# The second pair's token block with buffers, banks and semaphores of its own, interleaved with the first pair's

### What does this kernel compute?

```python
def _L0_tok_ref(x, ...):                     # the token block
    h = silu(conv1d(xt, w_compress))         # 128 -> 64 channels, 1 tap
    h = silu(conv1d(h, w_main, padding=1))   # 64 -> 64, 3 taps
    h = conv1d(h, w_expand)                  # 64 -> 128
    y = layer_norm(h + identity)
    ff = gelu(y @ w_ff1.T) @ w_ff2.T         # 128 -> 64 -> 128
    y = layer_norm(ff + y)
    return maximum over 3 neighbouring tokens of y     # 748 tokens are left
h = _L0_tok_ref(x)
h = h + _L0_attn_ref(_layernorm(h))          # q, k, v, decay; 8 heads of 16
h = h + _L0_ffn_ref(_layernorm(h))           # gate, shared and expert feed-forward, top 2 of 4 experts
```

### What was edited?

A new stage E is pair 1's token block with its third norm (the steps up to the normalised n3). Stage A is split into `front` (these steps) and `heads`; the string of A runs through front and heads of pair 0, then heads of pair 1, then front and heads of pairs 2 and 3. The new string alternates E with stage A of pair 0, and after that come most of pair 0's attention steps with no A or E step between them. E has buffers of its own, laid into rooms that are unused at that time (those of scores, experts and attention results), semaphores of its own, and PSUM banks 4 to 7. Pair 1 keeps the wide form of the norms (both sequences in each part), which only pair 0 had. Its x is loaded right behind pair 0's, ahead of the second part of the weights. Some waits are added where a stage of pair 0 first writes a room or bank that E or pair 1's heads still use.

```diff
+def front_steps(p):
+    def norm(name):
+        return [f"{name}_{part}{s}" for part, s in norm_order(p)]
+    return (["compress", "conv", "expand0", "expand1"] + norm("y") + ["ff1", "ff20", "ff21"] + norm("z")
+            + ["pool0", "pool1"] + norm("h"))
+
+HEAD_STEPS = ["q0", "q1", "k0", "k1", "v0", "v1", "k_tm0", "lam", "k_tm1", "cum", "vd"]
 def norm_order(p):
     parts = ("tm", "norm", "cm")
-    if p == 0:
+    if p <= 1:
         return [(part, s) for part in parts for s in range(2)]
     return [(part, s) for s in range(2) for part in parts]
-_COMMON = ("AAAAAAAAAAAAAAAAAAAAAAAAAAAAAAAAAAAAAAABABBABBABABBABBABABBABBABBABBABABABBABBAABBBABAABABABBABA"
-           "ABABABAABAABBABAAAACBABCAABCACCBCACBBCBCACBACBCABCBACBACBBCABBACABCBCBCACBCABACBBCABCBACCACCABCA"
...
+_COMMON = ("AAAAEAAAAEEAEAEEEEAAAEAAEAAEAEAAEAAAAAEAEEAAAEAAEEAEAAAEEEEAAEEBABEBBBBBBBBBBBBBBBBBBBBBBBBBBBBB"
+           "BBBBBBAABAABBABAAAACBACBACABACBBABCBBACBABBCBBCABCBCACCABCBCABCBACCACBCBACBACBCABCABBACBCABCCBCA"
...
+def blocks(front, heads):
+    return itertools.chain(front(0), heads(0), heads(1),
+                           *(part(p) for p in range(2, PAIRS) for part in (front, heads)))
...
+        early = dict(
+            xs=[t[:, :, :].rearrange("p a n -> p (a n)")[:, 0:SEQ] for t in sm], h1=early_h1, h2=early_h2,
+            r=[h_shared[0][0][:, :], h_shared[0][1][:, :]],
+            ntm=[exp_room[:, 0:NT * D].rearrange("p (t n) -> p t n", t=NT), acc_room[:, :, :]],
+            y=[h_shared[1][1][:, :], sil_room[:, :]],
...
+        def rooms(p, *names):
+            return [(early if p == 1 else own)[n] for n in names]
...
+        EARLY = {n: ctx.enter_context(nc.semaphore("second_" + n)) for n in TOKEN_BLOCK}
...
         def a_bank(p, first, second):
-            return second + (2 * first if p == 0 else 0)
+            return second + 2 * first + 4 * p if p <= 1 else second
+        def q_bank(p, first, second):
+            return second + 2 * first if p == 0 else second
...
             load(0)
+            load(1)
             sp.dma_start(W[:, W_FIRST:NW], wpack[:, W_FIRST:NW]).then_inc(w_rest, 16)
...
-            for p in range(1, PAIRS):
-                sp.wait_ge(*after("r1_ready", p - 1, 4))
+            for p in range(2, PAIRS):
+                sp.wait_ge(*after("r1_ready", 0 if p == 2 else p - 1, 4))
                 load(p)
...
-            def a_stage(p):
-                wide = p == 0
-                pe.wait_ge(x_in, p * 32 + 32)
-                if p:
+            def front(p):
+                wide = p <= 1
+                low = 4 if p == 1 else 0
+                if p == 1:
+                    pe.wait_ge(x_second, 32)
+                else:
+                    pe.wait_ge(x_in, (p - (p > 1)) * 32 + 32)
+                if p > 1:
                     pe.wait_ge(*after("cum_clipped", p, 0))
...
+                                if p == 1:
+                                    pe.wait_ge(*after("cum_clipped", p, 0))
...
                         if n == 0:
                             pe.wait_ge(*after("ktm_ready", p, 4))
+                            if p == 0:
+                                pe.wait_ge(*after("n3_ready", 1, 4))
...
-            walk("PE", A=a_stage, B=b_stage, C=c_stage)
+            walk("PE", A=blocks(front, heads), E=front(1), B=pairs(b_stage), C=pairs(c_stage))
...
+                        elif p == 0 and half == 0:
+                            dve.wait_ge(*after("r1_ready", 1, 4))
...
+                    if n == 0 and p == 0:
+                        dve.wait_ge(*after("pe_v", 1, 4))
```

More of the change, by code:

```diff
@@ L100, in b_steps, with pairs, walk @@
     return steps, tail
[L103 to L110 removed]
+_COMMON = ("AAAAEAAAAEEAEAEEEEAAAEAAEAAEAEAAEAAAAAEAEEAAAEAAEEAEAAAEEEEAAEEBABEBBBBBBBBBBBBBBBBBBBBBBBBBBBBB"
+           "BBBBBBAABAABBABAAAACBACBACABACBBABCBBACBABBCBBCABCBCACCABCBCABCBACCACBCBACBACBCABCABBACBCABCCBCA"
+           "AACABCCACCCABCAABCBCABBCBCCBCABACABACABBACBBCACACAACCCCCCCBCACAACCBBCACCACBBCABBCABBCABCBABCACBC"
+           "ABBACCBCBACCBBCABCACBABBCABCBACCABBCBCCAACACCAACCBCABACACBBCCABCBCCBACBACABACAACACCBCBBACAACBCBC"
+           "BACCABCBBBCBBCCBBBCBBCBBBCBCBBCBCBCCCCBCBCBCBCBCBCBCBCCBCCBCBCCBCCCBCCBBCCCCCCCCCCCCCCCCCCBCCBCC"
            "CBCBBBCBCCCCCCCCCCCCCCCCCCCCCCCCCCCCCCCCCCCCCCCCCCCCCCCCCCCCCCCC")
 ORDERS = dict(PE=_COMMON, ACT=_COMMON, DVE=_COMMON, POOL=_COMMON)
[L115 to L117 removed]
+def pairs(stage):
+    return itertools.chain.from_iterable(map(stage, range(PAIRS)))
+def blocks(front, heads):
+    return itertools.chain(front(0), heads(0), heads(1),
+                           *(part(p) for p in range(2, PAIRS) for part in (front, heads)))
+def walk(engine, **steps):
     for n in ORDERS[engine]:
         name = next(steps[n])
[L120 removed]
+        assert isinstance(name, str), name
+    assert not any(next(rest, None) for rest in steps.values())
+TOKEN_BLOCK = (
+    "h1_ready h2_ready r1_ready y_ready g_ready r2_ready z_ready pooled h_copied n3_ready stats var_ready "
+    "eps_added rstd_ready norm pe_compress pe_conv pe_expand pe_t pe_back pe_ff1 pe_ff2").split()
 PER_PAIR = dict(
@@ L260, in build, with sig @@
         cleared = ctx.enter_context(nc.semaphore("cleared"))
+        def sig(name, p):
+            return EARLY[name] if p == 1 and name in TOKEN_BLOCK else S[name]
         def after(name, p, count):
-            return S[name], p * N[name] + count
+            turn = p if name not in TOKEN_BLOCK or p == 0 else 0 if p == 1 else p - 1
+            return sig(name, p), turn * N[name] + count
         def sc(s, c):
@@ L366, in a_stage, with heads @@
                                ALU.subtract).then_inc(w_low, 1)
+                    yield name
+            def heads(p):
+                for name in HEAD_STEPS:
                     if name == "lam":
@@ L451, in c_stage @@
                     yield f"c{n}"
-            walk("POOL", A=a_stage, B=b_stage, C=c_stage)
+            walk("POOL", A=blocks(front, heads), E=front(1), B=pairs(b_stage), C=pairs(c_stage))
         @block.tensor
@@ L557, in a_stage, with heads @@
                             pe.wait_ge(*after("norm", p, 8 + sc(s, c) + 1))
-                            to_cm(ntm, s, c, a_bank(p, s, c)).then_inc(S["pe_back"], 1)
+                            to_cm(ntm, s, c, a_bank(p, s, c)).then_inc(sig("pe_back", p), 1)
                     yield f"h_{part}{s}"
+            def heads(p):
+                wide = p == 0
+                n3, = rooms(p, "y")
                 if p == 0:
@@ L855, in a_stage, with heads @@
                             A(n3[s][:, cols(c)], PS[:, a_bank(p, s, c), 0:CH],
-                              ACT.Identity).then_inc(S["n3_ready"], 1)
+                              ACT.Identity).then_inc(sig("n3_ready", p), 1)
                     yield f"h_{part}{s}"
+            def heads(p):
                 if p == 0:
@@ L864, in a_stage @@
                     act.wait_ge(*after("q_split", p, 0))
+                    act.wait_ge(*after("k_ready", p, 0))
                 for n, (name, projected, dst) in enumerate((("q", "pe_q", q), ("k", "pe_k", k))):
@@ L936, in c_stage @@
                         act.wait_ge(*after("pe_in", p, n + 1))
+                        if n == 0 and p == 0:
+                            act.wait_ge(*after("pe_v", 1, 4))
                         if n >= 3:
@@ L952, in _ @@
             act.wait_ge(w_first, 16)
-            act.wait_ge(cleared, 8)
-            walk("ACT", A=a_stage, B=b_stage, C=c_stage)
+            act.wait_ge(cleared, 10)
+            walk("ACT", A=blocks(front, heads), E=front(1), B=pairs(b_stage), C=pairs(c_stage))
         @block.vector
@@ L1000, in normalise @@
                                                    ALU.subtract, ALU.mult)
-                        last.then_inc(S["norm"], 1)
+                        last.then_inc(sig("norm", p), 1)
                 def residual(c, projected, bias, other, ready):
@@ L1045, in a_stage, with heads, lam_step @@
                     yield f"h_{part}{s}"
+            def heads(p):
+                lam_steps = [0]
+                def lam_step(ins):
+                    ins.then_inc(S["lam_step"], 1)
+                    lam_steps[0] += 1
+                    dve.wait_ge(*after("lam_step", p, lam_steps[0]))
                 if p == 0:
@@ L1122, in divide @@
                         dve.wait_ge(*after("f_low", p, 0))
+                    elif i == 0:
+                        dve.wait_ge(*after("pooled", 1, 4))
                     nd = PS[0:TOK, 4, 0:2 * HEADS * HP].rearrange("p (s a b) -> p s a b", s=2, a=HEADS)
@@ L1323, in _ @@
             V.memset(second[0:EXP + 1, :], 0.0).then_inc(bias_split, 1)
-            walk("DVE", A=a_stage, B=b_stage, C=c_stage)
+            walk("DVE", A=blocks(front, heads), E=front(1), B=pairs(b_stage), C=pairs(c_stage))
 def kernel(**inputs):
```

127 lines of the change are left out of this document (69 added, 58 removed).

### What does the profiler show before the change?

The page is one execution under the profiler, slowest core; times in us unless marked ns, Lnnn a source line. Parts: engine busy times, 40 slices in busy tenths (PEclk is TensorE's granted clock), DMA queues, the critical chain, the costliest instruction groups (busy, mean ns, idle before and its releaser), DMA issues.

```text
span 653.2 us, 10463 instructions
## 1 busy us (share of the span) xinstructions
PE 578.1 (89%) x3728; PEld 406.4 (62%) x3728; DVE 496.0 (76%) x1664; ACT 235.7 (36%) x564; POOL 200.3 (31%) x272
## 2 busy tenths in 40 slices
PE   4568799868899999999989999998899996979994
PEld 2344455544666677867566778667567874768773
DVE  0586677899688588999996888988975479874574
ACT  2416513158633532566226322624233320235000
POOL 1611323214624240435233221416342122233001
PEclk9656799998899999999999999999899999889998
DMA  6100010000001000000000000000000000000000
GB/s 228 48 1 1 0 49 2 1 2 0 2 3 47 2 1 2 1 18 7 5 22 1 1 2 2 1 24 2 24 1 1 2 1 14 11 23 1 2 23 23
DMA packets 8150, 9.74 MB, mean 15 GB/s; under 512 B 306, under 2 KB 6308, under 8 KB 8100
## 3 DMA queue, kind: packets, MB, share of 16 engines
q1 hardware_dynamic: 8100, 9.09, 4.4%
HBM read 6.03 MB, written 3.06 MB: 14 GB/s over the span
## 4 chain that ended last, share of the span: by engine, by line
PE 63%; DVE 24%; ACT 5%; issue 4%; POOL 2%; DMA 1%; POOLq 0%; SPq 0%; ACTq 0%; DVEq 0%
PE PS L630 7%; PE PS L782 6%; PE PS L784 5%; PE PS L783 5%; PE PS L657 4%; PE PS L652 4%; PE PS L760 3%; PE PS L737 3%; PE PS L466 3%; DVE ntm L998 3%; PE PS L738 3%; PE PS L739 2%; PE PS L485 2%; PE PS L664 2%; PE PS L461 2%
## 5 line engine op out<-in xcount | busy, mean ns | idle before, releaser
L782 PE MATMUL PS<-w_hi,h_hi 128*125 128x512 f32 x192 | 83.4, 435 | 8.5 <-DVE acc L1300 8.5
L1300 DVE SCALAR_TENSOR_TENSOR kept<-PS,comb,kept 125x128 f32<-125x128 f32 x192 | 65.8, 343 | 18.8 <-PE PS L784 18.7
L784 PE MATMUL PS<-w_hi,h_lo 128*125 128x512 f32 x192 | 76.3, 398 | 0.0
L783 PE MATMUL PS<-w_lo,h_hi 128*125 128x512 f32 x192 | 76.2, 397 | 0.0
L1106 DVE TENSOR_TENSOR sm<-PS,weights 125x500 f32<-125x500 f32 x96 | 60.3, 670 | 18.5 <-PE PS L630 18.4
L737 PE MATMUL PS<-f_hi,w_hi 128*128 128x250 f32 x192 | 62.2, 324 | 6.0 <-DVE h_shared L1272 4.2
L939 ACT ACTIVATE sil<-PS 128x250 f32<-128x250 f32 x96 | 36.1, 380 | 68.0 <-PE PS L739 65.0
L392 POOL TENSOR_TENSOR q_own<-q,weights 128x500 f32<-128x500 f32 x48 | 50.0, 1052 | 30.7 <-PE PS L630 30.7
L630 PE MATMUL PS<-q_own,k 64*125 64x500 f32 x192 | 56.5, 659 | 2.7 <-POOL q_own L392 2.0
L354 POOL TENSOR_TENSOR ve<-mv,weights 125x6 f32<-125x6 f32 x24 | 5.0, 208 | 171.4 <-DVE mv L989 171.2
L782 PEld LDWEIGHTS PS<-w_hi,h_hi 128*125 128x125 f32 x192 | 35.9, 187 | 32.2 <-DVE acc L1300 23.0
(11 more groups left out here) (154 smaller groups left out, 1250.7 us busy)
## 6 DMA issues: line engine op xcount, KB each, us to landing
x<-x_cm SPq DMA_DIRECT2D x8, 375.0 KB, 3.8
out<-kept SPq DMA_DIRECT2D x8, 312.5 KB
kept<-wsplit SPq DMA_DIRECT2D x4, 384.0 KB, 7.8
weights<-wpack SPq DMA_DIRECT2D x1, 884.0 KB, 6.7
out<-kept SPq DMA_DIRECT2D x8, 61.5 KB
weights<-wpack SPq DMA_DIRECT2D x1, 456.0 KB, 3.6
q_own<-wpack SPq DMA_DIRECT2D x2, 4.5 KB
```

Source lines behind the costliest of these rows:

```text
L782: mm(dst, hi, part("expert_out", 0, col, col + BANK), start=hh == 0, stop=False)
L783: mm(dst, hi, part("expert_out", 1, col, col + BANK), start=False, stop=False)
L784: last = mm(dst, lo, part("expert_out", 0, col, col + BANK), start=False, stop=hh == 1)
L1300: V.scalar_tensor_tensor(dst, src, share, dst, ALU.mult, ALU.add).then_inc(S["acc"], 1)
```

### How long did it take before?

| | |
|---|---|
| time, median of 3 runs | 659.92 us (657.02 to 661.14) |
| the profiled execution's own time | 654.98 us |
| its span | 653.2 us |
| PE busy | 578.1 us (89%), 3728 instructions |
| DVE busy | 496.0 us (76%), 1664 instructions |
| ACT busy | 235.7 us (36%) |
| POOL busy | 200.3 us (31%) |
| chain that ended last | PE 63%, DVE 24%, ACT 5%, issue 4% |

### What was expected?

The bound was taken to be pair 0's chain at first, then a chain of waits mostly on PE. 17 us lost at the start against 31 us won gave 14 to 15 us net: 645 us, 8 times in 10 between 635 and 657.

### Did it help?

The kernel now needs 1.4% less time.

| | before | after |
|---|---|---|
| time, median (lowest to highest) | 660.46 us (657.02 to 661.14) | 650.47 us (648.94 to 652.05) |
| ratio | | 0.9859, 95% interval 0.9817 to 0.9901 |
| span of the profiled execution | 653.2 us | 648.5 us |
| PE busy | 578.1 us | 580.7 us |
| DVE busy | 496.0 us | 495.6 us |

A forecast was written before the change was run, and what follows sets the result against it.

The forecast's parts named there:

- the loss at the start: Up to pair 0's first scores: these move from 78.13 us to near 95 us, 17 us lost.
- the gain in attention: Between first scores of pair 0 and of pair 1: 64 us instead of 95, 31 us won.
- the tail with pair 1's heads: End of pair 0's attention with pair 1's heads: 41 us, estimated at 28 us without some 12 us of DVE work.
- VectorE's total work: First stretch: 43.3 us busy by 80 us plus 30.7 us make 74 us, from near 16 us, with some 5 us waits.
- TensorE should not set the pace: First stretch, both token blocks together: more matmuls should lift TensorE's clock; no size given.
- The steps of attention: Pair 0's attention without token-block matmuls between: 3.0 us a step, 36 us for 12 steps.
- The later stages: Behind pair 1's first scores: they keep their work and order, so the gain should reach the end.

### Why the prediction held, and where its sum was off

The change moved pair 1's token block (projections, residuals, three norms, pooling) from beside pair 0's attention to beside pair 0's own token block. The forecast was 645 us, about 15 us faster; measured were 650.5 us against 660.5 us, a ratio of 0.986. The direction and the main mechanism were right; the sum was too high in both of its terms, the loss at the start and the gain in attention, and it left out TensorE's clock.

**The main cause of the gain.** Attention of pair 0 no longer shares TensorE and VectorE with a token block. From its first numerators to pair 1's first scores it takes 73.7 us instead of 87.6 us in the profiles, 13.9 us less: the 12 steps went from 48.5 to 38.9 us, with PE busy 45.5 and then 37.1 us, and the tail with pair 1's heads from 39.1 to 34.8 us. The counter-test, with pair 2's block put beside the same attention in the changed kernel, lengthened that stretch by 16.6 us and the kernel by 11 us.

**What it cost.** The forecast put the loss at the start at 17 us: first scores at 95 us, once VectorE had done some 74 us of work from 16 us on with 5 us of waits. That work took until the first numerators (VectorE busy 72.7 us from 16 to 96.8 us), and the first scores came ahead of its end, at 89.2 us. Counted at the numerators, which the kernel before had at 85.4 us, the loss was 11.4 us. The reason given, VectorE's total work, is half of the truth. From 20 to 80 us VectorE is busy 56.1 us of 60, and with 9.4 us of additions put on it the numerators came 7.5 us later and the kernel was 8.3 us slower. But work taken off it did not help: with half of pair 1's scaling (5.4 us of VectorE's time) moved to ScalarE the numerators came at 103.2 us and the kernel took 656.6 us; with pair 1's residuals (4.1 us) moved to TensorE and ScalarE they came at 99.3 us and it took 653.1 us, within the noise of the changed kernel's 650.5 us. In both, VectorE then waited for the longer chain of the other engines. That VectorE's work and the chain of the two blocks are about equally long there is the reading that fits all three; in none of them was the step order fitted to the new chain, so that rival is open. The block beside the first is still far better than behind it: put behind pair 0's heads, it made the kernel take 687.3 us.

**The clock.** The forecast said that TensorE should not set the pace, because more matmuls should lift its clock. From 20 to 60 us they did (granted clock 0.97 and 0.67, where it had been 0.57 and 0.50). But the pace was lost to the clock in two other places. Pair 0's first conv took 6.2 us instead of 4.05 us, because the clock rose to its full level only at 14.7 us, inside the conv, and not at 9.0 us, ahead of it; pair 0's first residual began at 18.1 us instead of 16.0 us. And from 83 to 100 us the clock was at half, behind a wait of 3.9 us. With only the later step order put back, the program is the same up to pair 1's heads, and in that run's profile the half level lasted only 6.8 us behind the same wait; there the first numerators came at 94.0 us and pair 1's first scores at 166.9 us, 3.6 us earlier.

**The steps of attention.** The forecast took 3.0 us a step, read from one step between two scores, and 36 us for 12. That step had no closing transposes in it, which come in every second one. Measured were 6.88 us for two, 38.9 us in all. With the transposes put later and into an idle bank, two steps took 6.44 us, with TensorE busy in all of it, and the kernel 647.7 us (within the noise of 650.5 us); the pace is that of TensorE's own work.

**The wait ahead of them, and the tail.** The forecast counted the steps from the first scores. These came at 89.2 us, but the first numerators waited until 96.8 us for the end of pair 1's block, whose banks and buffers attention needs: 7.6 us that the sum didn't have (5.4 us in that other profile, at the full clock). The kernel before had 7.2 us there too, hidden in the 95 us between the two pairs' first scores; so the loss and the gain were both put too high by counting from the scores, and these two errors nearly cancel. The tail was estimated at 28 us by taking 12 us of VectorE work out of it; it took 34.8 us. VectorE lost only 7.2 us there (34.5 to 27.3 us), and 4.3 us were won. Why not all 7.2 us is not shown: TensorE, with 17 matmuls fewer, was busy as long as before (27.9 and 27.8 us) at a granted clock of 0.77 instead of 0.91, and waits between the engines are the other candidate. The tail is the largest error of the sum, 6.8 us; the steps are 2.9 us.

So between the first scores of pair 0 and of pair 1 the forecast saw 64 us instead of 95 us, and 81.3 us were measured; with the smaller loss at the start, 2.5 us are left at pair 1's first scores where 14 to 15 us were forecast (6.1 us in the other profile).

**The later stages.** The forecast said that they keep their work and order. The change rewrote the order there too. In the profiles they took 478.0 us instead of 480.2 us, and with the old order put back behind pair 1's heads 479.7 us, so that is worth about 2 us in the profiles; the timed runs (649.9 us with the old order) don't tell it from nothing.

**What stays open.** These items make 4.7 us, the difference of the two profiled executions. The timed medians differ by 10 us. A second profile of the kernel before agreed with the first (655.2 and 655.0 us), and both lie below nearly all its timed executions (654.8 to 662.6 us). The changed kernel's profiled execution (650.5 us) is at its own median. Some 5 us of the measured gain are therefore lost in the timed executions of the kernel before, at a place that no profile shows. So it is in part luck that the forecast came so near: of the 14 us net that the sum saw at pair 1's first scores the profiles show 2.5 us, and by the two profiled spans alone (653.2 and 648.5 us) the kernel would be 0.7% faster and not over 1%.

### What carries over to other kernels?

When two chains share in-order engines, compare both the busiest engine's total and the chain: here VectorE was 94% busy from 20 to 80 us, 9.4 us more work on it cost 8.3 us, and less work bought with a longer chain won nothing. Count a stage from the instruction behind which it runs through, not from the first that can start: in both kernels the first scores were issued over 7 us before attention could go on, and counting from them put the loss and the gain both too high. Taking filler out of a stage wins only down to that stage's own bound, so read that bound over a whole period of its steps; in this one, two steps with the transposes. Before a few us are put down to a change, compare two profiles of the same program at that mark: here the first numerators differed by 2.75 us between two such profiles, in which the granted clock differed.

### What did the runs show of the hardware?

- Twelve VectorE additions of 375 columns from two tensors took 0.98 or 0.99 us a pair in four pairs of six, but 3.60 us in the pair beside GpSimd's subtractions of 128x768 elements; these are GpSimd's instructions in that run, ahead of and beside the pair at 38.42 us:

```profile
36.26 1.51 POOL L416 TENSOR_TENSOR h_exp<-h_exp,weights 125x6 f32<-125x6 f32 x1
37.74 7.71 POOL L425 TENSOR_TENSOR w_lo<-kept,w_hi 128x768 fp32r<-128x768 f32 x4
```

  VectorE's scaling from PSUM right behind, beside the same subtractions, kept its time (2.00 us for six, and 1.99 us elsewhere). The Trainium skill, "SBUF — State Buffer", section "SBUF: two separate sides", says that a VectorE instruction with two SBUF inputs and a GpSimd instruction that reads SBUF take turns on a shared pair of ports, and that one waits while the other holds it; the trace agrees, as the additions have two such inputs and the scaling has one PSUM input.
- TensorE's granted clock fell to half (1.2 of 2.4 GHz) at 88 us although extra matmuls had kept the engine busy from 76 to 86 us and no idle time behind them was longer than 1.1 us. The Trainium skill, "TensorE: Matmul & The Clock Gate", section "HAM oscillation — how this bites in real kernels", has the clock fall after long idle gaps of the engine. The changed kernel's trace agrees, where the fall at 83.0 us stands right behind a wait of 3.9 us; the run with the extra matmuls does not, and there the measurement decides.
- How long the clock stays low behind one and the same wait differs between executions: 17.1 us in the changed kernel's profile (83.0 to 100.1 us), 6.8 us in that of a kernel whose program is the same up to there (79.4 to 86.2 us). Between these two profiles pair 1's first scores moved by 3.6 us (170.5 and 166.9 us).
- The first conv's 12 matmuls took 4.05 us in both profiles of the kernel before and 5.5 to 7.0 us in every one with the second block. They start 0.63 us apart ahead of the first rise in the trace's clock record and 0.31 us apart behind it; the rise came at 9.0 and 9.5 us in the kernel before, ahead of the conv, and at 13.3 to 16.4 us in the others, inside it. A profile row that shows 1.00 ahead of that first entry does not say that the clock was full.
